# Half of the keys' bf16 parts made on GpSimd, and a second group of keys spread by DMAs

## The chip, the cores and the metric

The kernel runs on all 8 cores of one Trainium2 chip. Each core works on its own share, with no exchange between cores. The time is that of the slowest core, in microseconds of the device; the figure quoted for a kernel is the median of its runs.

## The reference

One layer: a layer norm, then causal attention with 16 heads of width 8 and a dense product in fp8 side by side, both added to the input.

```python
def layer(x, WQ, WK, WV, WO, kernel, s_in, s_k, bias):    # x: (2, 1024, 128) fp32
    xn = layernorm(x)
    Q, K, V = (heads(xn @ W) for W in (WQ, WK, WV))       # 16 heads of width 8
    score = einsum('bhqd,bhkd->bhqk', Q, K) / sqrt(8)     # causal mask above the diagonal
    att = softmax(score) @ V
    x2 = xn.astype(bf16)
    dense = fp8(x2 / s_in) @ fp8(kernel / s_k) * (s_in * s_k) + bias
    return x + att @ WO + dense
```

## The kernel before

Two batches are shared by 8 cores: each core takes all 1024 keys of a batch and 256 of its queries (every fourth), so its queries see keys of all ages. The 16 heads are 8 pairs; two pairs make a group of 4 heads (`NG = 4` groups, 0 to 3).

**Keys and queries in bf16 parts.** Scores must be exact to fp32, but fast matmuls want bf16. So keys and queries are cut into three bf16 parts each (`k_parts`, `q_parts`: value, rest, rest of the rest), and the six products of parts that matter are laid out over partitions: a head has 8 x 6 rows plus 3 for the negated maximum, and its half of the array is 64 rows. The laid-out keys are `kr` (128 partitions, 8 pairs, 1024 keys), the queries `qs` (for maxima) and `qm` (for scores). Keys come in two halves of 512 ("lots", n = 0 and 1).

How the parts are made: TensorE projects a half of the keys into a PSUM bank (`project_keys`, L651). ScalarE copies 64 rows of it in fp32 to `k_first` (`first_keys`, L431) and casts all 128 to the first part (`cut_keys`, L436). TensorE takes that part off the bank with a matmul by a negated identity (`take_off_keys`, L662), ScalarE casts the next part, and so on: three casts and two take-offs for each half.

How parts are laid out into `kr`: for groups 0 and 1 (pairs 0 to 3, `NEAR`) by "fills": TensorE multiplies the parts with selection matrices into a slot of two PSUM banks (`fill_keys`, `spread`, L695), and ScalarE copies the slot to `kr` (`take_fill`, L460), for (0, 0) with VectorE's help. For groups 2 and 3 (pairs 4 to 7) SyncE issues 12 DMAs from SBUF to SBUF (L314), 64 KB each, as each part is ready in both halves: 6 for the first part, 4 for the second, 2 for the third. GpSimd sets `kr` of these pairs to 1.0 beforehand (L323), since three rows must hold ones.

**The work of a group.** First its maxima: 9 units "A" (`max_scores`, L782), each a bank of scores that VectorE reduces (`take_max`, L579), in a ring of three banks. Group 0's maxima multiply `k_first` and `q_first` in fp32 and need no parts; those of the others need `qs` and `kr`, and TensorE waits for them at the group's first unit (group 1: its fills, and the second half's fill at the sixth unit; groups 2 and 3: `far_keys` of all 12 DMAs). VectorE joins the maxima, GpSimd splits them into three bf16 parts (`split_max`, L376 to L381), and TensorE fills `qm` with queries and maxima (`M`). Then five steps of scores (`S`, L815), each put through the exponential by ScalarE (L476), and five of products with the values (`P`, L836), then `T`, the transpose of the group's output. Slots (two) serve the fills and the scores alike.

**What sets the order.** TensorE's whole order stands written out in `ORDER`: `A` a unit of maxima, `kn` a take-off of half n, `q` of the queries, `Kgn` a fill of keys of group g and half n, `Qg` and `Mg` fills of queries, `V` a half of the values, `D` the dense product. The other engines walk the same plan for their share. GpSimd has a program of its own: constants, the selection matrices (L338), the fp8 quantising of the dense weights and of the activations (`quantise_big`, `quantise_small`), and the splits of the maxima between them. SyncE: the loads, the 12 spread DMAs, the store.

Of the kernel before, what the change touches and what calls it, by code (L numbers as in the profile page):

```python
# [9 lines left out]
ALU = mybir.AluOpType  # L10
# [32 lines left out]

NEAR = 4
FAR = PAIRS - NEAR
NEAR_GROUP = 2
# [46 lines left out]
ORDER = """  # L93
A A k1 k0 q A k0 A A K00 k1 q A K10 A A Q1 A K01 A A A K11 V A A Q3 M0 A A Q2 S A A S V A A S S P A
A P M1 A A A S P S A A P P S A S A S P P A A M2 A S A A S P S A A P P S S T P P M3 S P S D S P T P S
S P T S P P P P T
"""
# [22 lines left out]
def plan():  # L120

    ops, done = [], {}
    for word in ORDER.split():
        n = done[word] = done.get(word, -1) + 1
        if word == "A":
            ops.append(("A", *divmod(n, NA)))
        elif word[0] in "KQM":
            ops.append(("fill", (word[0], *map(int, word[1:]))))
        elif word[0] == "k":
            ops.append(("off K", int(word[1]), n))  # L130
        else:
            ops.append(({"S": "scores", "P": "values", "T": "turn out", "V": "V", "D": "dense", "q": "off Q", "w": "warm"}[word], n))
    return ops
# [12 lines left out]
def layer_kernel(nc, xk, xq, wq, wk, wv, wo, wf, s_in, s_k, bias, consts_in, out):  # L146
    ctx = ExitStack()
    with ctx:
# [25 lines left out]
        q_parts = sb("q_parts", [128, NP, SQ], bf16)  # L174
        k_first = sb("k_first", [HALF, S], fp32)
        q_first = sb("q_first", [HALF, 2, SQ], fp32)
# [67 lines left out]
        q_cut = sem("q_cut")  # L244
        k_left = [sem(f"k_left{n}") for n in range(2)]
        kr_set = sem("kr_set")
        far_keys = sem("far_keys")
        q_left = sem("q_left")
# [46 lines left out]
        @block.sync  # L295
        def _(sp):
            for n in range(2):
                sp.dma_start(xs[:, LOT * n:LOT * (n + 1), :], xk[n]).then_inc(x_loaded[n], 16)
            for n, w in enumerate((s_in, s_k)):
                sp.dma_start(scales[:, n:n + 1], w.rearrange("(a n) -> a n", a=1).broadcast_to([128, 1])).then_inc(f_loaded, 16)  # L300
            sp.dma_start(wf_sb[:], wf).then_inc(f_loaded, 16)
            sp.dma_start(bias_sb[:], bias.rearrange("(a n) -> a n", a=1).broadcast_to([128, D])).then_inc(f_loaded, 16)
            sp.dma_start(x_own[:], xq.rearrange("(t p) d -> p t d", p=128)).then_inc(x_own_loaded, 16)
            sp.dma_start(wo_sb[:], wo).then_inc(wo_loaded, 16)

            sp.wait_ge(kr_set, 1)
            for part in range(NP):
                for n in range(2):
                    sp.wait_ge(k_cut[n], part + 1)
                for h in range(2):  # L310
                    at = NEAR_GROUP * GROUP + h * FAR * DK
                    for i in K_TERMS[part]:
                        to = HALF * h + NP + DK * i
                        sp.dma_start(kr[to:to + DK, NEAR:PAIRS, :], k_parts[at:at + FAR * DK, part, :]).then_inc(far_keys, 16)  # L314

            sp.wait_ge(y_done, QT)
            sp.dma_start(out.rearrange("(t p) d -> p t d", p=128), y[:]).then_inc(stored, 16)
            sp.wait_ge(stored, 16)

        @block.gpsimd  # L320
        def _(pool):
            pool.memset(select[:].rearrange("p a b c m -> p (a b c m)").bitcast(u32), 0)
            pool.memset(kr[:, NEAR:PAIRS, :], 1.0).then_inc(kr_set, 1)  # L323
            pool.memset(vr[:, :, H * VC:], 1.0).then_inc(vr_set, 1)
# [47 lines left out]
            def split_max(g):  # L372
# [8 lines left out]
                pool.tensor_tensor(max_parts[:, g, :, 2], max_rest[:, g, :], max_parts[:, g, :, 1], ALU.subtract).then_inc(max_ready, 1)  # L381

            pool.wait_ge(f_loaded, 64)
            pool.wait_ge(factors_ready, 3)
            quantise_big(wf_sb[:], 1)
            quantise_small(wf_sb[:], w_fp8[:], 1).then_inc(w_quantised, 1)
            pool.wait_ge(xnT_ready, 2)
            pool.tensor_copy(f_x[:].rearrange("p (t k) -> p t k", t=KT), xnT_own)
            pool.drain()
            split_max(0)  # L390
            quantise_big(f_x[:], 0)
            split_max(1)
            quantise_small(f_x[:], x_fp8[:], 0).then_inc(x_quantised, 1)
            for g in range(2, NG):
                split_max(g)
            pool.wait_ge(bank_free, UNIT_AT["dense", 0] + 1)
# [4 lines left out]
        def _(act):  # L401
# [27 lines left out]
            def first_keys(n):  # L429
                act.wait_ge(k_projected[n], 1)  # L430
                act.activation(k_first[:, lot_keys(n)], ps[0:HALF, K_BANKS[n], :], ACT.Copy).then_inc(k_first_ready, 1)  # L431

            def cut_keys(n, part):
                if part > 0:
                    act.wait_ge(k_left[n], part)
                act.activation(k_parts[:, part, lot_keys(n)], ps[:, K_BANKS[n], :], ACT.Copy).then_inc(k_cut[n], 1)  # L436

            first_keys(0)
            cut_keys(0, 0)
            first_keys(1)  # L440
            cut_keys(1, 0)
            cut_keys(0, 1)
            cut_keys(1, 1)
            cut_keys(0, 2)
            cut_keys(1, 2)
            act.wait_ge(eye_cast, 3)
# [183 lines left out]
        def _(pe):  # L630
# [17 lines left out]
            def project_keys(n):  # L648
                pe.wait_ge(w_loaded[1], 16)
                pe.wait_ge(xnT_ready, n + 1)  # L650
                pe.matmul(ps[:, K_BANKS[n], :], w_sb[:, 1, :], xnT[:, lot_keys(n)], start=True, stop=False,  # L651
                          skip_group_check=True).then_inc(k_projected[n], 1)
# [6 lines left out]

            def take_off_keys(n, part):  # L660
                pe.wait_ge(k_cut[n], part + 1)
                pe.matmul(ps[:, K_BANKS[n], :], minus_eye[:], k_parts[:, part, lot_keys(n)], start=False, stop=part == NP - 2,  # L662
                          skip_group_check=True).then_inc(k_left[n], 1)

# [5 lines left out]
            def wait_slot(s):  # L670

                if s < S_RING:
                    if s == 1:
                        for n in range(2):
                            pe.wait_ge(k_cut[n], NP)
                    return
# [77 lines left out]
            def max_scores(g, i):  # L754
# [6 lines left out]
                elif i == 0:  # L761
                    wait_taken(("Q", g))
                    if 2 * g < NEAR:
                        wait_taken(("K", g, 0))
                    else:
                        pe.wait_ge(far_keys, 16 * 2 * TERMS)
                elif i == SECOND_HALF and 2 * g < NEAR:
                    wait_taken(("K", g, 1))
                pieces = A_BANKS[i]
# [30 lines left out]
            def scores(n):  # L800
                g, step = divmod(n, NSTEP)
                s = SLOT_AT["scores", n]
                if step == 0:
                    wait_taken(("M", g))
                    if 2 * g < NEAR:
                        for n in range(2):
                            wait_taken(("K", g, n))
                wait_slot(s)
# [43 lines left out]
            for op in PLAN:  # L852
# [11 lines left out]
                elif op[0] == "off K":  # L864
                    take_off_keys(*op[1:])
                elif op[0] == "off Q":
# [90 lines left out]
```

## Time and profile before

| | |
|---|---|
| median of 3 runs | 66.16 us (66.14 to 66.81) |
| profiled execution | 66.32 us, span of its slowest core (core 5) 64.7 us |
| spans of the 8 cores | 62.8 to 64.7 us |
| TensorE matmul busy | 55.3 us (85% of the span) |
| VectorE busy | 37.4 us (58%) |
| ScalarE busy | 38.5 us (60%) |
| GpSimd busy | 27.5 us (42%) |
| time of DMA packets on the queue of the loads and spreads | 9.0% of the 16 engines' span |

Busy time counts what an engine executes, averaged over all stages. It doesn't say where the engine was waited for: that is read from the chain of waits, and from the rows around the place in question. Times in the rows are microseconds from the start of the span, on the slowest core where no other is named.

### The profile page before, as it was taken

To read this page: it belongs to the slowest core of one execution; us is meant where nothing else is said; L and a number is where in the kernel's file an instruction comes from. 1 tells how busy PE (TensorE), PEld (TensorE's weight loads), DVE (VectorE), ACT (ScalarE), POOL (GpSimd) and SP (SyncE) were. 2 spreads that over 40 slices of the span, in tenths; PEclk is the share of its full clock that TensorE was granted. 3 is DMA by queue.
4 is the path that set the end of the run, shared out by engine and by line. 5 is a ranking of instruction groups with operands and counts; after the bars stand their busy time and mean duration, and the time that the engine had idled before them with its cause. 6 is when DMAs were issued, how large, how long until landed. Compare 5 with 4: busy or idle time off the path is not lost.

```text
span 64.7 us, 2852 instructions; the slowest of 8 cores (62.8 to 64.7 us)
## 1 busy us (share of the span) xinstructions
PE 55.3 (85%) x1080; PEld 30.0 (46%) x1080; DVE 37.4 (58%) x104; ACT 38.5 (60%) x57; POOL 27.5 (42%) x67
## 2 busy tenths in 40 slices
PE   0999679989999899997999969899999889995330
PEld 0334153322325443765755546546675545672220
DVE  2017888638598468697977695819874024150330
ACT  0171199766335536977995663965879369982200
POOL 4999930677773002888869881300004004000000
PEclk9999999999999999999999999999999999999995
DMA  0493240001232220000000000000000000000002
GB/s 0 79 305 80 62 129 0 0 0 42 91 115 87 85 81 10 5 0 15 0 0 0 10 0 10 0 0 10 0 0 10 0 0 10 0 0 10 0 0 81
DMA packets 2620, 2.15 MB, mean 33 GB/s; under 512 B 816, under 2 KB 1968, under 8 KB 2608
## 3 DMA queue, kind: packets, MB, share of 16 engines
q1 hardware_dynamic: 2032, 1.71, 9.0%
q10 hardware_dynamic: 576, 0.27, 1.6%
q8 instruction: 9, 0.15, 1.0%
q14 instruction: 3, 0.02, 0.1%
HBM read 1.06 MB, written 0.13 MB: 18 GB/s over the span
## 4 chain that ended last, share of the span: by engine, by line
PE 72%; DMA 7%; issue 6%; DVE 5%; ACT 3%; SPq 1%; DVEq 0%; ACTq 0%
PE ps L782 18%; PE ps L836 15%; PE ps L695 9%; PE ps L815 8%; DMA xs<-xk 7%; PE ps L739 3%; PE ps L727 3%; PE ps L788 3%; PE ps L645 3%; PE ps L797 2%; PE ps L662 2%; PE ps L651 2%; ACT probs L476 2%; DVE stats L501 1%; PE ps L821 1%
## 5 line engine op out<-in xcount | busy, mean ns | idle before, releaser
L579 DVE TENSOR_REDUCE part_max<-ps 128x1 f32<-128x512 f32 (+2 forms) x40 | 21.3, 579 | 7.8 <-PE ps L782 4.6
L476 ACT ACTIVATE probs<-ps 128x1024 f32<-128x1024 f32 (+1 forms) x20 | 17.9, 939 | 1.9 <-PE ps L821 1.6
L836 PE MATMUL ps<-probs,vr 128*32 128x256 f32 (+7 forms) x256 | 10.6, 291 | 0.1
L815 PE MATMUL ps<-qm,kr 64*128 64x256 bf16 (+7 forms) x128 | 7.2, 224 | 0.7 <-issue 0.3
L782 PE MATMUL ps<-kr,qs 64*32 64x512 bf16 (+3 forms) x144 | 7.3, 330 | 0.5 <-issue 0.5
L633 PE MATMUL ps<-idle 128*128 128x512 bf16 x18 | 5.9, 498 | 1.6 <-DVE idle L494 1.6
L782 PE MATMUL ps<-k_first,q_first 32*32 32x512 f32 (+3 forms) x96 | 6.8, 489 | 0.4 <-DVE q_first L549 0.4
L376 POOL CAST max_parts<-neg_max 128x8 bf16<-128x8 f32 x4 | 0.8, 198 | 14.5 <-DVE neg_max L584 14.3
L836 PEld LDWEIGHTS ps<-probs,vr 128*32 128x32 f32 x256 | 5.3, 109 | 2.1 <-issue 0.8
L460 ACT ACTIVATE kr<-ps,marks 128x1024 bf16<-128x1024 f32 (+1 forms) x4 | 4.0, 1008 | 2.3 <-PE ps L695 2.3
L436 ACT ACTIVATE k_parts<-ps 128x512 bf16<-128x512 f32 x6 | 3.4, 591 | 3.1 <-PE ps L662 3.1
L815 PEld LDWEIGHTS ps<-qm,kr 64*128 64x128 bf16 x128 | 3.2, 94 | 4.4 <-issue 4.1
L788 PE MATMUL ps<-consts 64*32 64x128 bf16 (+1 forms) x128 | 4.5, 216 | 0.0
L633 PEld LDWEIGHTS ps<-idle 128*128 128x128 bf16 x18 | 2.1, 121 | 4.9 <-issue 4.1
L821 PE MATMUL ps<-consts 64*128 64x64 bf16 x64 | 4.2, 189 | 0.0
L782 PEld LDWEIGHTS ps<-kr,qs 64*32 64x32 bf16 x144 | 2.6, 90 | 2.9 <-issue 1.9
L463 ACT ACTIVATE qm<-ps 128x256 bf16<-128x256 f32 (+1 forms) x4 | 2.0, 492 | 3.1 <-PE ps L727 3.0
L501 DVE BATCH_NORM_STATS2 stats<-xs 128x6 f32<-128x128 f32 x8 | 1.7, 281 | 3.5 <-DMA xs<-xk 3.5
L589 DVE RECIPROCAL sums_inverse<-ps 128x8 f32<-128x8 f32 x4 | 0.8, 207 | 4.9 <-PE ps L797 4.9
L788 PEld LDWEIGHTS ps<-consts 64*32 64x32 bf16 (+1 forms) x128 | 3.2, 93 | 0.9 <-issue 0.5
L782 PEld LDWEIGHTS ps<-k_first,q_first 32*32 32x32 f32 x96 | 2.0, 103 | 3.3 <-issue 3.1
L323 POOL MEMSET kr<- 128x4096 bf16 x1 | 3.5, 3515 | 0.0
(91 smaller groups left out, 84.2 us busy)
## 6 DMA issues: line engine op xcount, KB each, us to landing
kr<-k_parts SPq DMA_DIRECT2D x12, 64.0 KB
xs<-xk SPq DMA_DIRECT2D x2, 256.0 KB, 4.1
x_own<-xq SPq DMA_DIRECT2D x1, 128.0 KB, 5.6
out<-y SPq DMA_DIRECT2D x1, 128.0 KB, 1.9
consts<-consts_in ACTq DMA_DIRECT2D x1, 73.0 KB, 3.7
w_sb<-wk ACTq DMA_DIRECT2D x1, 64.0 KB, 4.9
w_sb<-wq ACTq DMA_DIRECT2D x1, 64.0 KB, 5.6
w_sb<-wv ACTq DMA_DIRECT2D x1, 64.0 KB, 6.3
```

Of the source, the lines that this page charges most:

```text
L323: pool.memset(kr[:, NEAR:PAIRS, :], 1.0).then_inc(kr_set, 1)
L436: act.activation(k_parts[:, part, lot_keys(n)], ps[:, K_BANKS[n], :], ACT.Copy).then_inc(k_cut[n], 1)
L460: last = act.activation(kr[:, 2 * g:2 * g + 2, lot_keys(op[1][2])][:, pairs, :], slot[:, pairs, :], ACT.Identity, bias=marks[:, 0:1])
L476: act.activation(probs[:, n % P_RING, :].rearrange("p (b c) -> p b c", b=2)[:, :, 0:used], slot_banks(s)[:, :, 0:used], ACT.Exp, scale=SCA ...
L579: last = dve.tensor_reduce(flat[:, at:at + 1], bank[:, col:col + 128 * tiles], AX.X, ALU.max, negate=True)
L633: pe.matmul(bank, idle[:, 0:128], idle[:], start=True, stop=True)
L695: last = pe.matmul(banks[:, a, 0:moving.shape[1]], select[rows, side, pair // groups, part, :], moving, start=(part == 0), stop=last_one a ...
L782: last = pe.matmul(bank[STRIP * n:STRIP * (n + 1), col:col + tiles * 128], *operands, start=(m == 0), stop=not masked and m == len(pieces) ...
L788: last = pe.matmul(bank[STRIP * n:STRIP * (n + 1), col:col + 128], consts[rows, FOLD], consts[rows, MASK], start=False, stop=col == masked ...
L815: pe.matmul(banks[:, h, at:at + width(t)], tile_keys(2 * g + a, t)[rows], qm[rows, 2 * g + a, STRIP * t:SQ], start=(at == 0), stop=False, ...
L821: last = pe.matmul(banks[:, h, col:col + 2 * width(t)].rearrange("p (a q) -> p a q", a=2)[:, :, 0:STRIP], consts[rows, MASK], fold[rows], ...
L836: last = pe.matmul(ps_out[32 * j:32 * j + 32, STRIP * t:SQ], vr[:, t, VC * (J * g + j):VC * (J * g + j) + VW], probs[:, n % P_RING, at:at ...
```

## The change

- GpSimd makes the three parts of the first half of the keys, from `k_first`, which now holds all 128 rows: cast, subtract, cast, subtract, with a drain between (four instructions). ScalarE's three casts of that half and TensorE's two take-offs go.
- Group 1's keys (pairs 2 and 3, `SIDE`) are laid out by SyncE too: 12 DMAs of 32 KB, issued part by part as before; the 12 of groups 2 and 3 (`FAR`) follow behind all of these. The fills `K10` and `K11` go, with their copies on ScalarE. TensorE waits for `side_keys` at group 1's first unit and for `far_keys` at the first of the later groups. The columns of the weights are reordered on the host to suit, and GpSimd sets pairs 2 to 7 to 1.0, not 4 to 7.
- On GpSimd the parts stand ahead of the quantising, and the splits of the maxima stand at other places between the quantising steps.

```diff
-NEAR = 4
-FAR = PAIRS - NEAR
+
+SIDE, SIDE_ROWS = slice(2, 4), (16, 48)
+FAR, FAR_ROWS = slice(4, PAIRS), (64, 96)
...
-A A k1 k0 q A k0 A A K00 k1 q A K10 A A Q1 A K01 A A A K11 V A A Q3 M0 A A Q2 S A A S V A A S S P A
-A P M1 A A A S P S A A P P S A S A S P P A A M2 A S A A S P S A A P P S S T P P M3 S P S D S P T P S
-S P T S P P P P T
+A A k q A A A K00 k q A A A Q1 A K01 A A A V A A Q3 M0 A A Q2 S A A S V A A S S P A A P M1 A A A S P
+S A A P P S A S A S P P A A M2 A S A A S P S A A P P S S T P P M3 S P S D S P T P S S P T S P P P P
+T
...
+            def spread_keys(part, pairs, rows, done):
+                for h in range(2):
+                    for i in K_TERMS[part]:
+                        to = HALF * h + NP + DK * i
+                        sp.dma_start(kr[to:to + DK, pairs, :],
+                                     k_parts[rows[h]:rows[h] + DK * (pairs.stop - pairs.start), part, :]).then_inc(done, 16)
+
             sp.wait_ge(kr_set, 1)
             for part in range(NP):
                 for n in range(2):
                     sp.wait_ge(k_cut[n], part + 1)
-                for h in range(2):
-                    at = NEAR_GROUP * GROUP + h * FAR * DK
-                    for i in K_TERMS[part]:
-                        to = HALF * h + NP + DK * i
-                        sp.dma_start(kr[to:to + DK, NEAR:PAIRS, :], k_parts[at:at + FAR * DK, part, :]).then_inc(far_keys, 16)
+                spread_keys(part, SIDE, SIDE_ROWS, side_keys)
+            for part in range(NP):
+                spread_keys(part, FAR, FAR_ROWS, far_keys)
...
-            pool.memset(kr[:, NEAR:PAIRS, :], 1.0).then_inc(kr_set, 1)
+            pool.memset(kr[:, 2:PAIRS, :], 1.0).then_inc(kr_set, 1)
...
+            whole, parts = k_first[:, lot_keys(0)], k_parts[:, :, lot_keys(0)]
+            pool.wait_ge(k_first_ready, 1)
+            pool.tensor_copy(parts[:, 0, :], whole).then_inc(k_cut[0], 1)
+            pool.drain()
+            pool.tensor_tensor(k_rest[:], whole, parts[:, 0, :], ALU.subtract)
+            pool.drain()
+            pool.tensor_copy(parts[:, 1, :], k_rest[:]).then_inc(k_cut[0], 1)
+            pool.drain()
+            pool.tensor_tensor(parts[:, 2, :], k_rest[:], parts[:, 1, :], ALU.subtract).then_inc(k_cut[0], 1)
+
             pool.wait_ge(f_loaded, 64)
             pool.wait_ge(factors_ready, 3)
             quantise_big(wf_sb[:], 1)
+            split_max(0)
             quantise_small(wf_sb[:], w_fp8[:], 1).then_inc(w_quantised, 1)
             pool.wait_ge(xnT_ready, 2)
             pool.tensor_copy(f_x[:].rearrange("p (t k) -> p t k", t=KT), xnT_own)
             pool.drain()
-            split_max(0)
+            split_max(1)
             quantise_big(f_x[:], 0)
-            split_max(1)
+            split_max(2)
             quantise_small(f_x[:], x_fp8[:], 0).then_inc(x_quantised, 1)
-            for g in range(2, NG):
-                split_max(g)
+            split_max(3)
...
             first_keys(0)
-            cut_keys(0, 0)
             first_keys(1)
-            cut_keys(1, 0)
-            cut_keys(0, 1)
-            cut_keys(1, 1)
-            cut_keys(0, 2)
-            cut_keys(1, 2)
+            for part in range(NP):
+                cut_keys(part)
...
-                        for n in range(2):
-                            pe.wait_ge(k_cut[n], NP)
+                        pe.wait_ge(k_first_ready, 2)
+                        pe.wait_ge(k_cut[1], NP)
...
-                    if 2 * g < NEAR:
-                        wait_taken(("K", g, 0))
-                    else:
-                        pe.wait_ge(far_keys, 16 * 2 * TERMS)
-                elif i == SECOND_HALF and 2 * g < NEAR:
-                    wait_taken(("K", g, 1))
+                    pe.wait_ge(side_keys if g == 1 else far_keys, 16 * 2 * TERMS)
...
-    near = w[:, :NEAR].reshape(D, 2, NEAR_GROUP, 2, DK).transpose(0, 2, 1, 3, 4)
-    far = w[:, NEAR:].transpose(0, 2, 3, 1)
-    weights["wk"] = np.ascontiguousarray(np.concatenate([near.reshape(D, -1), far.reshape(D, -1)], axis=1))
+    side, far = (w[:, pairs].transpose(0, 2, 3, 1) for pairs in (SIDE, FAR))
+    weights["wk"] = np.ascontiguousarray(np.concatenate(
+        [part.reshape(D, -1) for part in (w[:, 0], side[:, 0], w[:, 1], side[:, 1], far)], axis=1))
...
```

## Rows read from the trace of the kernel before

**Rows 1.** The page's chain of waits, share of the span by engine.
```profile
PE 72%; DMA 7%; issue 6%; DVE 5%; ACT 3%; SPq 1%; DVEq 0%; ACTq 0%
```

**Rows 2.** Stretches of time; the last columns: granted clock, share of DMA engines, GB/s.
```profile
22.00:24.00 2.00, 1.88 (x34) 1.09 (x36) 1.37 (x4) 0.60 (x1) 0.00 (x0) 1.00 0.28 95
32.00:38.00 6.00, 5.93 (x183) 3.18 (x181) 4.66 (x10) 4.30 (x7) 4.91 (x10) 1.00 0.01 3
```

**Rows 3.** Timeline of TensorE at two places: start, us, line, operands, count.
```profile
24.41 0.41 PE L782 MATMUL ps<-kr,qs 64*32 64x512 bf16 x8
...
32.09 0.40 PE L782 MATMUL ps<-kr,qs 64*32 64x512 bf16 x5
```

**Rows 4.** SyncE's queue: timeline, the spreads' durations (ns), and its longest wait.
```profile
1.06 0.86 SPq L298 DMA_DIRECT2D xs<-xk  x2
...
1.97 0.43 SPq L300 DMA_DIRECT2D scales<-s_in  x1
...
14.07 8.91 SPq L314 DMA_DIRECT2D kr<-k_parts  x12
...
L314 SPq DMA_DIRECT2D kr<-k_parts x12: 659/672/823, 14.1 to 22.3; - x12
...
SPq L309 <- ACT k_parts L436: 8.7, 2, 7.4
```

**Rows 5.** Data of DMAs: two short stretches, the store's issue, and its landing.
```profile
24.50:24.75 0.25, 0.25 (x12) 0.12 (x10) 0.15 (x2) 0.17 (x1) 0.00 (x0) 1.00 0.00 0
64.00:64.25 0.25, 0.00 (x0) 0.00 (x0) 0.00 (x0) 0.00 (x0) 0.00 (x0) 0.50 0.04 10
...
62.54 0.40 SPq L317 DMA_DIRECT2D out<-y  x1
...
out<-y SPq DMA_DIRECT2D x1, 128.0 KB, 1.9
```

**Rows 6.** The chain in order of time: a take-off, group 0's first fill, K11.
```profile
16.12 0.32 PE ps L662
...
17.65 0.75 PE ps L695 x6
...
25.07 0.76 PE ps L695 x6
```

**Rows 7.** Timeline of VectorE where group 1's maxima meet K11 and the values.
```profile
27.37 1.29 DVE L579 TENSOR_REDUCE part_max<-ps 128x1 f32<-128x512 f32 x2 [0.56 <-PE ps L788]
```

**Rows 8.** Timeline of ScalarE: the fp32 copy of the first half.
```profile
11.62 0.59 ACT L431 ACTIVATE k_first<-ps 64x512 f32<-64x512 f32 x1 [0.20 <-PE ps L651]
```

**Rows 9.** Timeline of GpSimd, and the longest of its waits (total, times, longest).
```profile
1.74 3.52 POOL L323 MEMSET kr<- 128x4096 bf16 x1
...
5.95 0.54 POOL L329 TENSOR_SCALAR minus_eye<-consts 128x128 bf16<-128x128 bf16 x1
...
11.73 0.72 POOL L343 TENSOR_SCALAR f_a<-wf_sb,half_inverse 128x128 f32<-128x128 bf16 x1 [3.07 <-DVE scale_both L543]
...
13.27 0.29 POOL L347 CAST f_big<-f_a 128x128 fp8e4<-128x128 f32 x1
...
14.92 0.45 POOL L353 TENSOR_TENSOR f_c<-f_c,f_b 128x128 f32<-128x128 f32 x1
...
19.63 0.40 POOL L388 CAST f_x<-xnT 128x256 bf16<-128x256 f32 x1
...
31.03 0.73 POOL L353 TENSOR_TENSOR f_c<-f_c,f_b 128x256 f32<-128x256 f32 x1
...
POOL max_parts L376 <- DVE neg_max L584: 14.3, 3, 7.8
```

**Rows 10.** First transpose on the slowest core and on core 6; end of core 3.
```profile
8.47 1.88 PE L645 MATMUL ps<-eye,xn 128*128 128x128 f32 x8 [0.99 <-DVE xn L521]
...
7.60 0.30 PE L645 MATMUL ps<-eye,xn 128*128 128x128 f32 x1
...
58.00:61.00 3.00, 1.71 (x8) 1.36 (x8) 0.49 (x3) 0.45 (x3) 0.00 (x0) 0.86 0.00 0
```

More of the change, by code:

```diff
@@ L128, in plan @@
             ops.append(("fill", (word[0], *map(int, word[1:]))))
-        elif word[0] == "k":
-            ops.append(("off K", int(word[1]), n))
+        elif word == "k":
+            ops.append(("off K", n))
         else:
@@ L174, in layer_kernel @@
         q_parts = sb("q_parts", [128, NP, SQ], bf16)
-        k_first = sb("k_first", [HALF, S], fp32)
+        k_first = sb("k_first", [128, S], fp32)
+        k_rest = sb("k_rest", [128, NK], fp32)
         q_first = sb("q_first", [HALF, 2, SQ], fp32)
@@ L244, in layer_kernel @@
         q_cut = sem("q_cut")
-        k_left = [sem(f"k_left{n}") for n in range(2)]
+        k_left = sem("k_left")
         kr_set = sem("kr_set")
+        side_keys = sem("side_keys")
         far_keys = sem("far_keys")
@@ L430, in first_keys, with cut_keys @@
                 act.wait_ge(k_projected[n], 1)
-                act.activation(k_first[:, lot_keys(n)], ps[0:HALF, K_BANKS[n], :], ACT.Copy).then_inc(k_first_ready, 1)
-            def cut_keys(n, part):
+                act.activation(k_first[:, lot_keys(n)], ps[:, K_BANKS[n], :], ACT.Copy).then_inc(k_first_ready, 1)
+            def cut_keys(part):
                 if part > 0:
-                    act.wait_ge(k_left[n], part)
-                act.activation(k_parts[:, part, lot_keys(n)], ps[:, K_BANKS[n], :], ACT.Copy).then_inc(k_cut[n], 1)
+                    act.wait_ge(k_left, part)
+                act.activation(k_parts[:, part, lot_keys(1)], ps[:, K_BANKS[1], :], ACT.Copy).then_inc(k_cut[1], 1)
             first_keys(0)
-            cut_keys(0, 0)
             first_keys(1)
-            cut_keys(1, 0)
-            cut_keys(0, 1)
-            cut_keys(1, 1)
-            cut_keys(0, 2)
-            cut_keys(1, 2)
+            for part in range(NP):
+                cut_keys(part)
             act.wait_ge(eye_cast, 3)
@@ L650, in project_keys @@
                 pe.wait_ge(xnT_ready, n + 1)
-                pe.matmul(ps[:, K_BANKS[n], :], w_sb[:, 1, :], xnT[:, lot_keys(n)], start=True, stop=False,
+                pe.matmul(ps[:, K_BANKS[n], :], w_sb[:, 1, :], xnT[:, lot_keys(n)], start=True, stop=n == 0,
                           skip_group_check=True).then_inc(k_projected[n], 1)
@@ L658, in project_queries, with take_off_keys @@
                           stop=False, skip_group_check=True).then_inc(q_projected, 1)
[L660 to L663, printed above, removed]
+            def take_off_keys(part):
+                pe.wait_ge(k_cut[1], part + 1)
+                pe.matmul(ps[:, K_BANKS[1], :], minus_eye[:], k_parts[:, part, lot_keys(1)], start=False, stop=part == NP - 2,
+                          skip_group_check=True).then_inc(k_left, 1)
             def take_off_queries(part):
@@ L804, in scores @@
                     wait_taken(("M", g))
-                    if 2 * g < NEAR:
+                    if g == 0:
                         for n in range(2):
-                            wait_taken(("K", g, n))
+                            wait_taken(("K", 0, n))
                 wait_slot(s)
@@ L864, in _ @@
                 elif op[0] == "off K":
-                    take_off_keys(*op[1:])
+                    take_off_keys(op[1])
                 elif op[0] == "off Q":
```

## The prediction

> **What bounds the kernel now.** I read the chain of waits first, to find the engine that sets the end; then TensorE's order of instructions where keys are made and first used; then SyncE's queue, since the change gives it more work; then GpSimd and ScalarE, for what moves between them.
>
> The profiled execution took 66.32 us, of which the slowest core's span is 64.7, so 1.6 lies around the span; the median of the runs is 66.16, 0.16 less. TensorE holds 72% of the chain, ScalarE 3% [rows 1]. TensorE is busy 1.88 of the 2 us from 22 to 24 and 5.93 of the 6 us from 32 to 38, at a granted clock of 1.00 [rows 2]. So time taken out of TensorE's stream counts nearly in full, and a wait put into it counts nearly in full too.
>
> The question is whether the keys arrive. Two places ask for them: the first maxima of group 1 start at 24.41, those of group 2 at 32.09 [rows 3]. Today group 1's keys come from TensorE and ScalarE, groups 2 and 3's from the 12 spread DMAs on SyncE's queue. These run back to back, 8.91 us for 12 from 14.07, each occupying the queue for 0.67 us; the loads on the same queue take 0.43 each, whether they carry 0.5 KB or 256 KB [rows 4]. The last starts at 22.3 [rows 4], and by 24.5 no data moves any more [rows 5], so its own has come at some 2.1 us after its start. For the output store a landing is on record: 1.9 us after its start at 62.54, so at 64.4, some 0.4 after its data has all but stopped, at a share of 0.04 from 64.0 on [rows 5]. A spread DMA therefore lands about 2.5 us after it starts: today's last at 24.8, with 7.3 us to spare before 32.09. SyncE waited for the key parts only before the first (8.7 us in 2 waits), never for the later parts [rows 4].
>
> **The change part by part.**
>
> 1. *TensorE loses work.* The two take-offs of the first half of the keys go (0.32 each, 0.6 for two), and group 1's fill from the first half (0.75) [rows 6]. That is 1.35 before group 1's maxima, which TensorE would reach at 24.41 - 1.35 = 23.05. The second fill (0.76 at 25.07 [rows 6]) goes behind them; there VectorE, whose reductions of about 0.65 each run one behind another with a gap of only 0.56 here [rows 7], limits the gain to about 0.5.
>
> 2. *ScalarE loses work*: three casts of 0.6 and two fills of 1.12. It holds 3% of the chain [rows 1]: worth nothing by itself.
>
> 3. *GpSimd makes the parts of the first half.* Two casts and two subtractions on 128x512. A cast is 0.40 at 256 columns and 0.29 at 128, so 0.62 at 512; a subtraction 0.73 and 0.45, so 1.28; with three gaps of 0.15, 4.25 us. GpSimd sits idle for 3.07 us up to 11.73, so it is free since 8.66 [rows 9] (10.4 after step 5); the ScalarE copy that it reads is there at 12.2 [rows 8]. Parts ready at 12.9, 15.0 and 16.5. TensorE asks for the third at its first fill, 17.6 now [rows 6], about 17.2 then: covered by 0.7. Bounds: 4.25, or twice that if it is disturbed. The quantising that starts at 11.73 moves behind it, and the four splits of the maxima are put between its parts so that none waits for a part longer than now. GpSimd waits 14.3 us for VectorE's maxima in three of the splits [rows 9], which takes up the 4.25: nothing. Without that cover the fourth group's split, and with it TensorE's last fill, would be late by up to 4.25.
>
> 4. *SyncE gets twelve more DMAs ahead of the twelve it has.* This is the step that decides. The new ones move 32 KB each instead of 64. Issue time of this smaller form is not in the trace. Bounds: 0.43, that of the loads, and 0.67, that of the same form at twice the size [rows 4]. I take 0.67: between 0.5 KB and 256 KB the loads show no dependence on size at all, so what makes this form dearer is more likely its shape, which stays. With 0.04 between issues the period is 0.71, and 0.15 longer behind each of three waits: exactly today's timing of 12, so the last side DMA starts at 22.3 again. Its third part needs the second half's third cast, about 19.0 by the new order, before 21.5: not late. It lands at 24.8, or 24.6 for half the data. So group 1's maxima, reachable at 23.05, wait until about 24.65: 1.6 us of TensorE idle, and the whole gain of step 1 ahead of this point is gone (+0.2 against 24.41).
>
>  Then the far DMAs: the twelfth starts at 22.3 + 12 x 0.71 = 30.8 and lands at 33.3. Between 24.65 and there TensorE's stream is shorter by 0.5 net, so it is at group 2's maxima by 31.8 and waits 1.5 us. They start at 33.35 in place of 32.09: **+1.25 us**. Bounds: landing counted from the data's end alone, +0.85; with the 0.15 also paid three times among the far ones and a landing 0.3 later, +2.0.
>
>  Queued behind that wait on TensorE is everything: the next two score steps, hence two exponentials, then the first products with the values. From 32 to 38 TensorE is busy 5.93 of 6 us [rows 2], so there is nothing to catch up in; its later gaps wait for engines which it feeds itself. I allow a recovery of 0 to 0.3 and take 0.
>
> 5. *Longer clearing of the spread keys*: 6144 columns for 4096, 3.52 x 1.5 = 5.28, +1.76 on GpSimd. Behind it are the identity and its negative, done at 6.49 [rows 9], then at 8.25; TensorE's transposes wait for them and start at 8.47 on the slowest core, at 7.60 on core 6 [rows 10]. Slowest core: 0 (0 to 0.2). A core like 6 loses 0.7, and its span is 63.4: it stays the shorter one.
>
> Sum: 66.32 + 1.25 = 67.57 for the profiled execution; less 0.16, **67.4 us**.
>
> Here a rule speaks against me. The trace shows 0.67 us of queue per spread DMA while the 16 engines that carry the data are busy to 0.28 [rows 2, 4]: the queue, not the data, sets the rate. The Trainium skill, page "DMA: Bandwidth & Descriptors", section "Issuing engines are not separate DMA queues", says that the sequencer's time to start a DMA is usually small beside the DMA itself. By that rule the added twelve would hide, and the time would be the first rival's.
>
> **The rivals.**
>
> *Cheap issue, faster.* If the half-size form issues like a load, period 0.47, the side DMAs end with a start at 19.6 (held by the third cast near 19.0) and land at 22.0, before TensorE asks at 23.05. The last far one starts at 20.1 + 7.8 = 27.9 and lands at 30.4; TensorE, 1.35 + 0.5 earlier, is there at 30.25. Gain 1.65: 64.5 us. The point from which it decides: group 2's keys come no later than 32.09 if the period of the twelve is at most 0.60. For: the price of a smaller form is unseen. Against: the flat 0.43 of the loads. 0.13.
>
> *In between, no change.* If the excess of 0.24 over a load scales with the data, the period is 0.59; group 2 starts at 31.9 and the time is 66.0. The same end is reached if the main case's stall is at its lower bound and 0.3 is made good. 0.22 together, 0.04 of it from the main case.
>
> *Worse.* TensorE idles 1.6 and 1.5 us in two places. At the end of core 3, with TensorE busy 1.71 of 3 us, its granted clock came down to a mean of 0.86 [rows 10], part of the time at the lower level, 1.2 GHz. If that happens behind one of the stalls, some 3 us of TensorE's work at half rate add 1.5: 68.9. Likewise, if GpSimd's parts take twice as long they end at 20.9, the second half's third cast comes 1.1 after SyncE's need and all landings slip by 1.1: 68.5. Against the first: over the whole middle of the kernel the level held at 1.00 through gaps of half a microsecond. 0.09.
>
> **How the numbers follow.** Main case, +0.55 to +2.0: 0.60, of which 0.04 counts as no change, at its low end; worse 0.09; in between 0.18; faster 0.13. A measurement of this kernel tells 1% (0.66 us) from nothing. Slower 0.56 + 0.09 = 0.65; same 0.22; faster 0.13. The range leaves out the faster case and the worst: from 65.9, just under the in-between case, to 68.4, the main case's upper bound with a little to spare.
>
> **What will show it.** SyncE's queue: 24 spread DMAs back to back from about 14 to 31.5, or gaps if it is not the bound; the median issue time is the number to read first. In the waits of TensorE: two waits on spread DMAs, near 23 and near 32. GpSimd's four key instructions done by 16.5. ScalarE without casts of the first half. I am wrong if the small form issues in well under 0.67, if landing takes much less than 2.5 us, or if the later half of the kernel takes the delay back.

## The result, and the profile after

The changed kernel takes 68.27 us (median of 4 runs, 67.47 to 70.94) against 66.22 for the kernel before (4 runs beside it, 66.14 to 66.81): ratio 1.029, 95% interval 1.023 to 1.035. The medians are 2.05 us apart; by the ratio it is 1.9. The forecast was 67.4, +1.25, with a range of 65.9 to 68.4. The profiled execution took 68.32 us. In some executions of a kernel the cores of one die, or of both, run at a lower granted clock and the time is some per cent longer; the ratios leave these out (here the 70.94).

The page of the kernel after: the span, the busy times, TensorE's busy tenths in 40 slices of 1.67 us, its granted clock, the DMA share, then the chain that ended last by engine and by line.

```profile
span 66.7 us, 2824 instructions; the slowest of 8 cores (65.5 to 66.7 us)
PE 54.6 (82%) x1066; PEld 30.4 (46%) x1066; DVE 37.1 (56%) x104; ACT 34.6 (52%) x52; POOL 32.7 (49%) x71
PE   0999489799999704998959999989999999994540
PEclk9999999999999996579999999999999999999955
DMA  0382240001201112222210000000000000000002
PE 44%; SPq 26%; DMA 12%; ACT 5%; issue 5%; DVE 4%; DVEq 0%; ACTq 0%
```

In the chain TensorE's share is 44% where it was 72% [rows 1], and SyncE's queue, a stranger there before, holds 26%. In TensorE's row the 15th slice is empty (0) and the 21st half so (5); its clock is down to 6, 5 and 7 in the 16th to 18th slice, and again to 5 at the very end.

TensorE's wait on the slowest core, core 7 (us in total, times, longest), then all SyncE issues of the spread DMAs (shortest, median and longest in ns, first and last start):

```profile
PE ps L792 <- DMA kr<-k_parts: 3.7, 2, 2.9
L313 SPq DMA_DIRECT2D kr<-k_parts x24: 659/672/1604, 14.2 to 32.1; - x24
```

Both waits named in the forecast are there. The median issue of 0.672 us is the same as before to the nanosecond [rows 4], though half of the DMAs carry half the data. The queue runs from 14.2 to 32.7.

Five steps of the chain of waits on that core (start, us, step):

```profile
18.06 1.60 SPq L313
...
23.50 0.67 SPq L313
...
31.35 0.67 SPq L313
32.06 2.83 DMA kr<-k_parts
35.03 0.52 PE ps L792 x8
```

The chain runs down SyncE's queue and reaches TensorE through the last landing. The sixth issue took 1.60 us; all others took 0.66 to 0.82. TensorE's own order on the same core, its first maxima of group 1, of group 2 and what stands around them, in brackets the idle time before:

```profile
22.18 0.82 PE L710 MATMUL ps<-k_parts,select 32*128 32x512 bf16 x6
25.91 1.04 PE L792 MATMUL ps<-kr,qs 64*32 64x512 bf16 x12 [2.90 <-DMA kr<-k_parts]
26.88 2.07 PE L754 MATMUL ps<-w_sb,xnT 128*128 128x128 f32 x8
...
33.08 1.16 PE L754 MATMUL ps<-w_sb,xnT 128*128 128x128 f32 x8
35.03 0.52 PE L792 MATMUL ps<-kr,qs 64*32 64x512 bf16 x8 [0.79 <-DMA kr<-k_parts]
...
63.00 1.04 PE L904 MATMUL ps<-wo_sb,attT 128*128 128x128 f32 x4 [0.26 <-ACT attT L505]
```

Group 1 starts at 25.91 for 24.41 and group 2 at 35.03 for 32.09 [rows 3]. The same eight matmuls of L754 take 2.07 us behind the first wait and 1.16 later. The table by stretches says why (us of the stretch, then busy time and count of TensorE's matmuls, its weight loads, VectorE, ScalarE and GpSimd, the granted clock, the DMA share, GB/s):

```profile
22.00:24.00 2.00, 1.00 (x18) 0.28 (x10) 0.86 (x2) 0.90 (x1) 0.39 (x3) 1.00 0.16 41
24.00:26.00 2.00, 0.09 (x4) 0.12 (x4) 0.00 (x0) 0.22 (x1) 1.51 (x5) 0.91 0.22 67
26.00:28.00 2.00, 2.00 (x17) 1.39 (x17) 1.36 (x3) 0.00 (x0) 1.41 (x5) 0.50 0.32 102
28.00:30.00 2.00, 2.00 (x47) 1.27 (x48) 1.07 (x2) 0.67 (x2) 0.51 (x2) 0.74 0.27 88
```

TensorE is idle for nearly 3 us, and then its clock is at 0.50, the lower level of 1.2 GHz, until about 29; this happened on all eight cores. GpSimd on the same core:

```profile
1.73 5.22 POOL L331 MEMSET kr<- 128x6144 bf16 x1
12.42 0.61 POOL L394 CAST k_parts<-k_first 128x512 bf16<-128x512 f32 x1 [2.05 <-ACT k_first L450]
13.20 1.16 POOL L396 TENSOR_TENSOR k_rest<-k_first,k_parts 128x512 f32<-128x512 f32 x1 [0.17 <-issue]
14.49 0.61 POOL L398 CAST k_parts<-k_rest 128x512 bf16<-128x512 f32 x1
15.26 1.16 POOL L400 TENSOR_TENSOR k_parts<-k_rest,k_parts 128x512 bf16<-128x512 f32 x1 [0.16 <-issue]
```

The parts are ready at 16.4, and TensorE's first fill starts at 17.18: GpSimd's half of the change works as planned.

### The profile page after: what moved, and what is told of

Same layout as the page of the kernel before. It is cut to its first block, busy times and chain, and to the rows that moved or that the text cites. A ratio compares the mean times of both kernels' runs of the same rounds, so it can differ in the third digit from the quotient of the medians.

```text
span 66.7 us, 2824 instructions; the slowest of 8 cores (65.5 to 66.7 us)
## 1 busy us (share of the span) xinstructions
PE 54.6 (82%) x1066; PEld 30.4 (46%) x1066; DVE 37.1 (56%) x104; ACT 34.6 (52%) x52; POOL 32.7 (49%) x71
## 4 chain that ended last, share of the span: by engine, by line
PE 44%; SPq 26%; DMA 12%; ACT 5%; issue 5%; DVE 4%; DVEq 0%; ACTq 0%
SPq L313 25%; PE ps L846 15%; DMA xs<-xk 7%; PE ps L825 7%; PE ps L792 5%; DMA kr<-k_parts 4%; PE ps L666 3%; PE ps L660 3%; PE ps L807 2%; PE ps L742 2%; PE ps L710 2%; PE ps L904 2%; ACT probs L491 2%; DVE stats L516 1%; PE ps L798 1%
## 5 line engine op out<-in xcount | busy, mean ns | idle before, releaser
L846 PE MATMUL ps<-probs,vr 128*32 128x96 f32 (+7 forms) x256 | 10.7, 291 | 0.0
L331 POOL MEMSET kr<- 128x6144 bf16 x1 | 5.2, 5222 | 0.0
L466 ACT ACTIVATE vr<-ps 128x512 f32<-128x512 f32 x2 | 1.2, 600 | 5.0 <-PE ps L754 4.9
L455 ACT ACTIVATE k_parts<-ps 128x512 bf16<-128x512 f32 x3 | 1.8, 595 | 3.7 <-PE ps L677 3.7
```

The source lines that it names most:

```text
L331: pool.memset(kr[:, 2:PAIRS, :], 1.0).then_inc(kr_set, 1)
L846: last = pe.matmul(ps_out[32 * j:32 * j + 32, STRIP * t:SQ], vr[:, t, VC * (J * g + j):VC * (J * g + j) + VW], probs[:, n % P_RING, at:at ...
```

## The experiments

My theory: the added issues on SyncE's queue, at 0.67 us each whatever their size, set when both groups' keys arrive; all else costs nothing. Its rivals: the clock that fell behind the first wait, GpSimd's parts, the longer clearing, the traffic itself. In the ratios the kernel before is that of the same chip (65.66, 65.87 and 65.67 us on the three chips).

**One part alone: GpSimd's parts.** Group 1 gets its fills on TensorE back.

```diff
-A A k q A A A K00 k q A A A Q1 A K01 A A A V A A Q3 ...
+A A k q A A A K00 k q A K10 A A Q1 A K01 A A A K11 V A A Q3 ...
...
-                spread_keys(part, SIDE, SIDE_ROWS, side_keys)
-            for part in range(NP):
                 spread_keys(part, FAR, FAR_ROWS, far_keys)
```

> Only the first part of the change: GpSimd makes the first half's parts; group 1's fills stay on TensorE, and SyncE issues its 12 DMAs as before. Theory A (SyncE's queue sets the time of the changed kernel, by 24 issues in a row): no new stall, TensorE has 0.6 us less to do before group 1, so 65.4 to 66.0 us. Theory B (the fall of TensorE's clock behind the stall of group 1 costs the time): the same, since there is no stall and no fall. Theory C (GpSimd's parts or the order of its work cost the time): slower than 66.8.

Measured: ratio 0.990 (0.981 to 0.999). On its slowest core group 1 starts at 23.66 and group 2 at 31.65, with no wait on a spread DMA. This half of the change gains 1%.

**The other part alone: side DMAs.** ScalarE and TensorE make the first half's parts as before; the spreads are those of the change.

```diff
+                spread_keys(part, SIDE, SIDE_ROWS, side_keys)
+            for part in range(NP):
+                spread_keys(part, FAR, FAR_ROWS, far_keys)
...
-A A k1 k0 q A k0 A A K00 k1 q A K10 A A Q1 A K01 A A A K11 V A A Q3 ...
+A A k1 k0 q A k0 A A K00 k1 q A A A Q1 A K01 A A A V A A Q3 ...
```

> Only the second part of the change: group 1's keys by 12 more DMAs, while ScalarE and TensorE still make the parts of both halves. Theory A: all of the loss is here: group 1's maxima start near 25.7 and group 2's near 34.9, 68.0 to 68.6 us. Theory B: the same time, with a clock of 0.94. Theory C: at most 67.

Measured: ratio 1.028 (1.019 to 1.037), as much as the whole change loses. TensorE's two waits and SyncE's issues on its slowest core:

```profile
24.98 1.04 PE L786 MATMUL ps<-kr,qs 64*32 64x512 bf16 x12 [1.39 <-DMA kr<-k_parts]
34.71 0.59 PE L786 MATMUL ps<-kr,qs 64*32 64x512 bf16 x8 [1.32 <-DMA kr<-k_parts]
L313 SPq DMA_DIRECT2D kr<-k_parts x24: 659/672/822, 14.3 to 31.1; - x24
```

No issue is long here, yet both waits stand. The last issue starts at 31.1 and the keys are used only 3.6 us later: a landing can take longer than the 2.5 us that I had taken. The 1% that GpSimd's parts gain alone is not seen in the whole change: TensorE only comes to the first wait sooner. Where no issue was long it waits there 1.8 to 2.1 us in the changed kernel (cores 4 and 6) and 1.3 to 1.4 here.

**The side DMAs left out.** Group 1's keys stay all 1.0, so its scores are not those of the reference; TensorE's work is that of the changed kernel.

```diff
-                spread_keys(part, SIDE, SIDE_ROWS, side_keys)
-            for part in range(NP):
                 spread_keys(part, FAR, FAR_ROWS, far_keys)
...
-                    pe.wait_ge(side_keys if g == 1 else far_keys, 16 * 2 * TERMS)
+                    pe.wait_ge(kr_set if g == 1 else far_keys, 1 if g == 1 else 16 * 2 * TERMS)
```

> The changed kernel with the 12 side DMAs left out, so that group 1 works on keys which are all 1.0; its time alone counts. Theory A: group 1's maxima start near 22.9 with no wait, the far keys land at 25.1, and the work taken off TensorE shows: 64.4 to 65.0 us. Theory B: the same, the clock stays at 1.00. If the work that the change removes had been hidden before, 66.

Measured: 63.35 us, ratio 0.965 (0.959 to 0.971). Group 1 starts at 23.09 and group 2 at 30.39. The longer clearing and GpSimd's parts are still in it. Between this kernel and the changed one stand the twelve side DMAs alone, and they are worth 6% of the time (0.965 against 1.029).

**The clock held up.** Twelve matmuls on zeros stand in the place of the first wait.

```diff
-A A k q A A A K00 k q A A A Q1 A K01 A A A V ...
+A A k q A A A K00 k q A A A Q1 A K01 w w w w w w w w w w w w A A A V ...
```

> The changed kernel with 12 matmuls of zeros, about 2.6 us, on TensorE ahead of group 1's first maxima, where it waits for the side keys. They keep it busy through the stall. Theory A: the clock holds 1.00, yet group 2's maxima still start at 34.9 to 35.0, when the far keys land, so 67.7 to 68.3 us. Theory B: with the clock held, the time falls to 66.5 to 67.2.

Measured: ratio 1.030 (1.022 to 1.038), as slow as the changed kernel. The fillers, group 2's first maxima and a stretch on core 3:

```profile
22.58 2.76 PE L648 MATMUL ps<-idle 128*128 128x512 bf16 x12
33.87 0.60 PE L792 MATMUL ps<-kr,qs 64*32 64x512 bf16 x8 [1.13 <-DMA kr<-k_parts]
24.00:26.00 2.00, 2.00 (x20) 0.70 (x18) 0.21 (x1) 0.00 (x0) 1.53 (x4) 1.00 0.26 94
```

The clock stayed at 1.00 on all eight cores from 22 to 34. The matmuls on zeros end at 25.3, while group 1 could start at 24.5 to 24.7 where no issue was long (cores 4 and 6 of the changed kernel); yet group 2 starts at 33.6 to 33.9, as on core 6 there (33.85). TensorE waited 0.8 to 1.1 us for the far keys, on core 6 of the changed kernel 0.4. So neither the fallen clock nor a later start of group 1 set the time: the landing of the far keys did.

**The same DMAs on two queues.** SyncE issues the 12 for the first head of each pair, ScalarE the 12 for the second, side before far on each; ScalarE's stand between its casts and behind its fills.

```diff
             sp.wait_ge(kr_set, 1)
+            wait_cut(0)
+            spread(0, 0)
+            wait_cut(1)
+            spread(1, 0)
+            spread(0, 0, True, slice(0, 2))
...
+            act.wait_ge(k_cut[0], 1)
+            act.wait_ge(k_cut[1], 1)
+            spread_keys(act, 0, 1, only=slice(0, 1))
+            cut_keys(1)
+            spread_keys(act, 0, 1, only=slice(1, 3))
...
+            FAR_AFTER = {("fill", ("K", 0, 0)): (0, slice(0, 1)), ("fill", ("Q", 1)): (0, slice(1, 3)), ("fill", ("K", 0, 1)): (1, slice(None))}
```

> The changed kernel with the 24 spread DMAs shared: SyncE issues those of the first head of each pair, ScalarE's queue those of the second, 12 each, the side keys first, the far ones behind. ScalarE does them in its idle time up to 27 us. Theory A (one queue's 24 issues in a row set the time): the side keys land near 22, the far ones by 29, neither is waited for, 64.4 to 65.2 us and a clock above 0.97. Theory D (the transfers themselves, not the issues, are the limit): no better than 67.5. A rival within A: ScalarE's own work is delayed by 8 us of issuing, then 65.5 to 66.5.

Measured: 63.64 us, ratio 0.967 (0.964 to 0.970): it beats both kernels, with all 24 DMAs in it. SyncE's 12 issues, two of ScalarE's runs of issues, and the first maxima of groups 1 and 2 on the slowest core:

```profile
14.20 9.10 SPq L302 DMA_DIRECT2D kr<-k_parts  x12
15.45 2.94 ACTq L302 DMA_DIRECT2D kr<-k_parts  x4
23.48 2.14 ACTq L302 DMA_DIRECT2D kr<-k_parts  x3
22.94 0.67 PE L820 MATMUL ps<-kr,qs 64*32 64x512 bf16 x12
30.47 0.41 PE L820 MATMUL ps<-kr,qs 64*32 64x512 bf16 x8
```

The two maxima have no bracket: TensorE no longer waits for spread DMAs. The time is that of the kernel without side DMAs within its interval, so the same bytes over the same 16 engines cost nothing. The traffic falls as a rival, and the queue stands. The Trainium skill, page "DMA: Bandwidth & Descriptors", section "Issuing engines are not separate DMA queues", says that issuing on several engines saves only the sequencer's time, which is usually small. That this time is saved is borne out; that it is small is not: here it is 0.67 us times 12.

**The clearing shortened.** Pairs 2 to 7 are set as 32-bit words that hold two ones.

```diff
-            pool.memset(kr[:, 2:PAIRS, :], 1.0).then_inc(kr_set, 1)
+            pool.memset(kr[:, 2:PAIRS, :].rearrange("p a s -> p (a s)").bitcast(fp32), TWO_ONES).then_inc(kr_set, 1)
```

On the changed kernel:

> The changed kernel with only that clearing by 32-bit words. Theory A: all that stands behind SyncE's first issue moves with it, by 0 to 0.4 us, 67.2 to 68.2 us, and still 24 issues in a row. If the step that I had put at 0 on the slowest core is worth more than that, below 67.

and on the one with two queues:

> The kernel with two queues, and GpSimd clears the spread keys in one go of 32-bit words, each two bf16 ones, in place of bf16 elements: 3072 words for 6144. Clearing 768 words took 0.74 us, so about 3.0 us for 5.2, which ends before VectorE normalises the input. If the longer clearing cost 0.4 us at the head of most cores, 63.2 to 63.5 us; if the slowest core is one whose input comes late, 63.6 as with two queues. Unlike the late clearing it can't meet VectorE's work.

The clearing takes 2.66 us in place of 5.22. With two queues the ratio is 0.967 (0.963 to 0.972), no different from without it: the longer clearing costs nothing there. For the changed kernel no ratio is given: its four runs are 66.69, 66.98, 70.13 and 70.69. The two lower ones lie at 1.016 and 1.020 of the kernel before, below the 1.029 (1.023 to 1.035) of the changed kernel, and below the 67 under which the expectation had called step 5 too cheap. Two runs don't decide it: up to some 0.8 us of the loss may be the longer clearing's. Its profile (of the 66.98 run) shows something else. First maxima of groups 1 and 2 and the stretch between them, core 0 and then core 5:

```profile
23.74 0.65 PE L793 MATMUL ps<-kr,qs 64*32 64x512 bf16 x12 [1.83 <-DMA kr<-k_parts]
32.86 0.52 PE L793 MATMUL ps<-kr,qs 64*32 64x512 bf16 x8 [1.66 <-DMA kr<-k_parts]
24.00:31.00 7.00, 6.59 (x164) 4.78 (x156) 6.11 (x12) 3.95 (x6) 2.69 (x7) 1.00 0.30 99
```

```profile
24.72 0.65 PE L793 MATMUL ps<-kr,qs 64*32 64x512 bf16 x12 [1.85 <-DMA kr<-k_parts]
33.82 0.52 PE L793 MATMUL ps<-kr,qs 64*32 64x512 bf16 x8 [0.70 <-DMA kr<-k_parts]
24.00:31.00 7.00, 5.98 (x116) 3.91 (x117) 4.72 (x9) 2.10 (x5) 3.30 (x9) 0.76 0.28 94
```

Core 0 kept its clock (1.00), core 5 (0.76) and the other six did not, and both need 9.1 us from one group to the next, as do all eight cores of this kernel (9.07 to 9.13): what the clock takes comes off the wait for the far keys (1.66 and 0.70).

**The clearing split.** Pairs 2 and 3 are set behind the selection matrices, so that the identity comes earlier.

```diff
-            pool.memset(kr[:, 2:PAIRS, :], 1.0).then_inc(kr_set, 1)
+            pool.memset(kr[:, 4:PAIRS, :], 1.0)
...
+            pool.memset(kr[:, 2:4, :], 1.0).then_inc(kr_set, 1)
```

On the changed kernel and on the one with two queues:

> The changed kernel with only the clearing of pairs 2 and 3 moved behind the selection matrices. The transposes start at 7.6 to 8.0 on the early cores again and SyncE's issues up to 0.4 us earlier. As everything behind hangs on those issues, 67.8 to 68.1 us; no change at all if the slowest core is one whose input comes late.

> As the kernel with two queues, and GpSimd sets pairs 2 and 3 of the spread keys to 1.0 behind the selection matrices, not ahead of the identity. If the longer clearing costs the head of the kernel 0.4 us on most cores, as their first transposes suggest, this is 0.2 to 0.4 faster than the kernel with two queues; if the slowest core is one whose input comes late anyway, no difference.

Measured: ratios 1.055 (1.047 to 1.062) and 1.014 (1.011 to 1.018), 2.5% and 4.9% worse than the kernels that they change. With two queues half the cores start group 0's maxima at 12.3 to 12.5 and the others only at 14.1 to 16.3; the unchanged one has them all at 12.9 to 13.3. VectorE's normalising, GpSimd's moved piece and TensorE's transposes on core 0, then all four normalisings there; the last line is one of core 3, which had normalised before its memset:

```profile
8.58 1.95 DVE L538 TENSOR_SCALAR xn<-xs,moments,rstd 128x128 f32<-128x128 f32 x2
8.59 1.80 POOL L349 MEMSET kr<- 128x2048 bf16 x1
10.61 0.68 PE L662 MATMUL ps<-eye,xn 128*128 128x128 f32 x4 [1.43 <-DVE xn L538]
L538 DVE TENSOR_SCALAR xn<-xs,moments,rstd x4: 332/1014/1882, 7.7 to 8.8; 128x128 f32<-128x128 f32 x4
```

```profile
7.75 0.59 DVE L538 TENSOR_SCALAR xn<-xs,moments,rstd 128x128 f32<-128x128 f32 x2
```

The instruction that takes 0.33 us takes 1.88 beside the memset, and ends with it. The move let VectorE's work meet the memset on some cores and miss it on others. It works from SBUF to SBUF. The Trainium skill, page "GPSIMD Engine Reference", section "1. Specifications", has GpSimd's SBUF interfaces shared with VectorE, with contention for some of VectorE's instructions; in this pair the trace agrees, with 1.88 us for 0.33, a full stop.

**Half of the far DMAs on ScalarE.** The side DMAs and the first heads' far ones stay on SyncE; ScalarE issues six behind its last fill of group 0's keys. The second kernel has nine matmuls on zeros in the first wait as well.

```diff
-                spread_keys(part, FAR, FAR_ROWS, far_keys)
+                spread_keys(sp, part, FAR, FAR_ROWS, far_keys, (0,))
...
+                    if op[1] == ("K", 0, 1):
...
+                            spread_keys(act, part, FAR, FAR_ROWS, far_keys, (1,))
```

> The changed kernel with all side DMAs still on SyncE's queue, and half of the far ones (the second heads') issued by ScalarE behind its last fill of group 0. Group 1's stall stays, group 2's keys land near 30.5. Theory A: only the first stall is left, group 1 starts near 25.2; with the clock at 1.00 group 2 would start at 32.6 and the time be 66.2. Theory B, now that no later wait hides it: the clock falls behind the stall on most cores and adds up to 1.3 us, 67 to 67.5.

> As before this one, with 9 matmuls of zeros, about 2 us, on TensorE in group 1's stall. The clock holds 1.00 and group 2 starts near 32.6: 66.0 to 66.5 us. The difference to the kernel without them is the price of the clock's fall where nothing hides it; theory A alone says there is none.

Meant to price the fallen clock where no far wait hides it. The first: ratio 1.025 (1.019 to 1.030), group 2 at 32.45 to 33.8, and no wait for the far keys. The time is the one that the expectation gave to the fallen clock, but the cores speak against it. The stretch behind the first wait on core 0, then on core 4:

```profile
26.00:28.00 2.00, 2.00 (x20) 1.38 (x18) 1.11 (x2) 0.00 (x0) 1.54 (x5) 0.50 0.51 87
26.00:28.00 2.00, 2.00 (x59) 1.22 (x57) 2.00 (x4) 0.00 (x0) 1.54 (x5) 1.00 0.51 93
```

Core 4 kept its clock at 1.00 and started group 2 at 33.55; core 0, at 0.50, started it at 33.48. What goes with the time is ScalarE's run of six issues: where it took 4.7 us (cores 1, 3, 5, 7) group 2 started at 32.45 to 32.6, where it took 5.7 (cores 0, 2, 4, 6) at 33.5 to 33.8. Core 5:

```profile
23.00 4.69 ACTq L302 DMA_DIRECT2D kr<-k_parts  x6
27.84 0.60 ACT L466 ACTIVATE vr<-ps 128x512 f32<-128x512 f32 x1 [3.92 <-issue]
```

The six issues hold ScalarE for 4.7 us, and it is idle for 3.9 ahead of its copy of the values. The second kernel's runs lie at 67.69 to 69.73, too far apart for a ratio. In its one trace, of the 69.73 run, the two grew to 6.25 and 5.5 us on core 6, and TensorE idled 2.1 us for ScalarE's fill of the queries, behind which its clock fell after all, only later:

```profile
30.92 0.50 PE L716 MATMUL ps<-q_parts,select 32*128 32x256 bf16 x6 [2.12 <-ACT qm L478]
```

So here too the fall was hidden, this time behind ScalarE, and its price alone was not isolated. What the pair does show: issues moved to a second engine in one piece become that engine's wait.

**The price of an issue.** Behind the 12 DMAs of the kernel before SyncE issues 15 more into an unused buffer: three each of 16 rows into 8, of 8 rows with two parts each, of 16 rows, of 32 rows (64 KB), and of 8 rows (16 KB).

```diff
+            for j in range(3):
+                sp.dma_start(spare[0:8, 2 * j:2 * j + 2, :], k_parts[16:32, 0, :]).then_inc(probed, 16)
...
+            for j in range(3):
+                sp.dma_start(spare[64:96, j, :], k_parts[64:96, 0, :]).then_inc(probed, 16)
+            for j in range(3):
+                sp.dma_start(spare[96:104, j, :], k_parts[16:24, 0, :]).then_inc(probed, 16)
```

> The kernel before, with 15 more copies inside SBUF on SyncE's queue behind the spread DMAs, into a buffer of their own, three of each form: 16 rows into 8 rows of 2x1024 (32 KB, the form of the side DMAs); 8 rows of 2x1024 into the same (32 KB); 16 rows of 1024 into the same (32 KB); 32 rows of 1024 into the same (64 KB); 8 rows of 1024 into the same (16 KB). If the regrouping of rows makes an issue take 0.67 us, only the first form does and the others take 0.43; if it is a source and a destination both in SBUF, all take 0.67; if it is the number of 8 rows on a side, the first, second and last.

All five on core 3, in that order:

```profile
L319 SPq DMA_DIRECT2D spare<-k_parts x3: 666/666/666, 23.0 to 24.4; - x3
L321 SPq DMA_DIRECT2D spare<-k_parts x3: 624/645/656, 25.1 to 26.5; - x3
L323 SPq DMA_DIRECT2D spare<-k_parts x3: 568/572/573, 27.2 to 28.4; - x3
L325 SPq DMA_DIRECT2D spare<-k_parts x3: 575/575/582, 29.0 to 30.3; - x3
L327 SPq DMA_DIRECT2D spare<-k_parts x3: 624/645/660, 30.9 to 32.3; - x3
```

Size doesn't count: 8 rows cost 0.645 with 32 KB and with 16, and 16 rows with 32 KB cost as much as 32 rows with 64 (0.572 and 0.575). Eight rows are dearer than 16 or 32 by 0.07, regrouping rows adds 0.02, and between that and a load's 0.43 [rows 4] lie 0.14 that all of these forms share. So none of the three explanations ahead of this run holds alone. It is a single run, with three issues of each form.

## Why the prediction was right, and where it was not

The sign, the place and the two waits came as forecast; the size was 2.05 for 1.25 us. That the time still lies within the range owes something to luck: group 2 started 1.68 us later than forecast, and 0.9 of that was met by a recovery that the forecast had put at 0.

*Step 1, TensorE's lost work: right.* It ran dry at 23.00; 23.05 was forecast. *Step 2, ScalarE's lost work, worth nothing: not tried alone.* *Step 3, GpSimd's parts: right.* They took 4.0 us for 4.25, ready at 16.4 for 16.5; that half alone is at 0.990.

*Step 4, the price of an issue: right*, 0.672 us, and the pick between 0.43 and 0.67 decided the sign. Its reason, the shape, holds for 0.09 of the 0.24 in between; the other 0.14 is shared by every form that was tried inside SBUF. Two of its terms were too small:

- *The rate of the queue.* The twelfth issue started at 23.50, forecast 22.3; the last at 32.06, forecast 30.8. Of these 1.2 us 0.93 is the one issue of 1.60; the rest is mostly a first start 0.1 later and a third issue of 0.80 for 0.67. Six of the eight cores had such an issue, of 1.3 to 1.7 us, in this execution; the four other kernels with 24 issues on SyncE had none above 0.84 on any core. What lengthened the sixth issue stays open: instructions of another queue were being fetched meanwhile, but also on the two cores that had no long issue. The loss does not rest on it: the side DMAs alone lose as much (1.028) with no issue above 0.83 in their trace.
- *The landing.* Forecast 2.5 us from the start of the issue (24.5 less 22.3 is 2.2 and not the 2.1 that it was built on); the side ones took 2.4, the last far one 2.83, and its first maxima 2.97. Where a core had no long issue, landing and rest alone remain: core 6 started group 2 at 33.85. Core 4, also without one, waited 1.7 us and started at 34.94, 4.3 after its last issue. The landing is no constant, and what lengthened it on core 4 is open.

Group 2 thus started at 35.03, 1.68 behind the forecast 33.35: 1.26 for the queue and 0.42 for the landing.

*Recovery 0 (to 0.3): wrong.* From group 2's first maxima to the last product with the values the slowest core needed 25.3 us; the slowest one of before needed 26.7, but its other cores 25.5 to 26.1. So 1.3 came back. Of that 0.2 to 0.8 is a true recovery, going by the other cores; the rest goes with gaps of 0.5 and 0.3 us which the core on which I had built the sum had in that stretch, and which a delayed core need not repeat. The tail gave 0.4 of it back: on core 7 the clock fell again at 63 us and the last product took 1.04 for 0.68. Sum: 2.94 - 1.33 + 0.39 = 2.0, the span's difference of 66.7 and 64.7.

*Step 5, the longer clearing, 0 on the slowest core: not decided.* Group 0's first maxima start at 12.9 to 13.4 on the eight cores, where they had started at 12.3 to 13.2: the early ones (12.3 to 12.5) lose some 0.4 to 0.6, forecast 0.7, the latest 0.2. With two queues shortening the clearing gained nothing; on the changed kernel the two lower runs (66.69, 66.98) leave up to 0.8 us for it.

*The rivals.* Cheap issue and the in-between case fell with the 0.672. The fallen clock of the "worse" case did come, on every core, where I gave it only a part of 0.09; its price of 1.5 us did not, since the wait for the far keys absorbed it (the clock held up left the time at 1.030). Its other condition, GpSimd's parts at twice their time, did not come. I had put the two waits into one sum without seeing that a loss between them is paid out of the second. The chance of that event was too low: waits of 1.8 to 2.9 us are far from the half-microsecond gaps on which I had judged it.

*What stays open*: the long issue, the spread of the landings, what the longer clearing costs on the changed kernel, and the fallen clock's price where nothing hides it.

## What to carry to other kernels

Count the DMA issues of each queue up to the moment when a stage's data is asked for, and multiply by the price of one issue from the trace: here 24 x 0.71 us = 17 us on one queue from 14.2 on, so until 31 and then the landing, against a need at 30.5 (group 2's start with two queues), while the data engines were busy to 0.32 at most in the stretches shown of the changed kernel. When a change puts more issues ahead of others, move some to a second queue, in the gaps of that engine and ahead of need, not in one run before its own late work. Of two waits in series behind one queue the last one set the time here, and what was lost between them was free.

## What the runs showed of the hardware

- An issue's price did not depend on size (8 rows: 0.645 us for 32 KB and for 16) and hardly on which of the two queues it was on (medians 0.67 on SyncE, 0.68 on ScalarE, though ScalarE's longest took 1.1 to 1.3 us with two queues), and the two issued beside each other.
- A memset on GpSimd stops a normalising of VectorE from SBUF to SBUF until it ends: 1.88 us for 0.33. Moving an idle engine's work by a few microseconds cost 2.5 to 5% that way.
- GpSimd clears by the element, not the byte: 5.22 us for 6144 bf16 elements, 2.66 for the same bytes as 3072 words.
- TensorE's clock fell to 0.50 behind a wait of 1.8 to 2.9 us, on all cores of the changed kernel, and was back at 1.00 by 31. Behind waits of 1.83 to 1.86 us in the kernel with the shortened clearing only core 0 kept it; behind 1.81 to 1.86 in the one with half of the far DMAs on ScalarE cores 4 and 5 did.
- The last landing came 2.8 to 4.2 us after the start of its issue, on different cores of one execution.
